# A vision tower on one core: the first half strip of the image loaded in two parts by columns, with the attention weights between them, and eight unread products ahead of it in place of 16

## The chip, the cores and the metric

The kernel runs on one core of a Trainium2 chip. A core has TensorE (PE, matrix products; its weight loads are shown as PEld), VectorE (DVE), ScalarE (ACT), GpSimd (POOL) and SyncE (SP, which here issues the DMAs), and 16 DMA engines that carry what SP and ACT issue. The metric is the time of one execution on the device in microseconds (us), lower is better. What is compared is the median of several runs; the profile is of one more execution.

## What is computed

64 images of 3 x 224 x 224 in float32 are cut into patches of 16 x 16 (196 places, 768 values each), projected to 128 features, sent through one attention block and one block of six experts. Cut to what matters here:

```python
patches = img.reshape(B, C, Hp, p, Wp, p).transpose(0, 2, 4, 1, 3, 5).reshape(B, S, C * p * p)
h = jnp.einsum('bsk,ek->bse', patches, w) + b
h = h + attention(layernorm(h), Wq, Wkv, Wo)      # over the first axis: the 64 images, 8 heads of 64, causal
h = h + experts(layernorm(h), router_w, W1, b1, W2, b2)   # top 2 of 11 routes over 6 experts
```

The attention runs along the axis of the images, for each of the 196 places by itself.

## The kernel before

**Tiles.** A row of patches (16 pixel rows, 14 places) is a strip. Two strips are in work at once: partitions 0 to 63 of xbuf hold the 64 images of the upper strip, 64 to 127 those of the lower. xbuf has two halves by columns (HALF_W = 7 places, 112 pixels, each), each with its own semaphore, x_in[0] and x_in[1]. A tile is one place column of both strips (128 rows: 2 places x 64 images), and two tiles make a duo. Duo 0 is places 0 and 1, duo 1 is 2 and 3, duo 2 is 4 and 5, and duo 3 is place 6 (left half) and place 7 (the first of the right half).

**Steps.** The first phase is a pipeline over 49 duos and one over the steps n = -3 to 50 (steps, line 105). Every engine has its own list for a step. VectorE packs a duo's patches out of xbuf (pack, line 1091), PE transposes them (turn_x, 785), ScalarE takes the transposes (xT), PE projects (project, 797), VectorE adds the bias to h0, takes the statistics and makes z, and PE goes on with keys, values and scores of the attention. The second phase, the experts, runs over 32 pairs of images from about 720 us.

**The start.** SyncE's queue holds, in order: six DMAs for the left half of xbuf (load_x(sp, 0, 0), three channels for each strip, each 64 images x 16 pixel rows, one packet of 112 floats = 448 bytes for each), wq, wk, wv (packets of 512 bytes), wo (2048 bytes), and six DMAs for the right half. ScalarE issues the patch weights tw_raw and the bias. PE first transposes tw_raw (line 764), then multiplies 16 times the identity by the mask into a bank that nobody reads (768), and waits then in turn_x for VectorE's packed patches. A product of 128x512 in float32 is shown as two passes, so the 16 are 32 in the trace. turn_weights (773) waits for all four attention weights, between the transposes and the projection of duo 1.

**Waits on x.** pack waits for a half of xbuf at that half's first place, so duo 0 waits for all six DMAs of the left half (96 counts of x_in[0]) and duo 3 for the six of the right one at its second tile. Duos 0 and 1 are packed at once, duo 2 at the end of step -1, after woT and the means and variances of duo 1 and ahead of the Newton steps that make z of it (newton_step, 1072). Later strips are loaded piece by piece (load_for, 409), each after a wait of SyncE on the packing that frees its half.

Of the kernel before, what the change touches and what calls it, by code (L numbers as in the profile page):

```python
# [28 lines left out]
IMAGES, CHANNELS, SIDE, PATCH = 64, 3, 224, 16  # L29
# [22 lines left out]
HALF_W = GRID // 2  # L52
# [46 lines left out]
def until(eng, sem, value):  # L99

    if not isinstance(value, int) or value > 0:
        eng.wait_ge(sem, value)
# [44 lines left out]
def build(nc, x, tok_w, tok_b, wq, wkv, wo, router_w, w1, b1, w2, b2, part_w, out):  # L147
    h1_dram = nc.dram_tensor("h1_dram", (IMAGES, PLACES, D), F32, kind="Internal").ap()
    ctx = ExitStack()
    with ctx:  # L150
        def sb(name, shape, dt=F32, at=ctx):
            return at.enter_context(nc.sbuf_tensor(name, shape, dt))

        def sem(name):
            return ctx.enter_context(nc.semaphore(name))
# [21 lines left out]
        xbuf = sb("xbuf", [P, 2, CHANNELS * PATCH, HALF_W * PATCH], at=one)  # L177
# [77 lines left out]

        tw_in, bias_in, attn_w_in, mlp_w_in = sem("tw_in"), sem("bias_in"), sem("attn_w_in"), sem("mlp_w_in")
        x_in = [sem("x_in0"), sem("x_in1")]
        consts, zeroed, prep_pe, prep_ev, prep_hi, prep_lo = \
            sem("consts"), sem("zeroed"), sem("prep_pe"), sem("prep_ev"), sem("prep_hi"), sem("prep_lo")

# [34 lines left out]
        def load_piece(eng, r, half, piece):  # L295


            a, c = piece // CHANNELS, piece % CHANNELS
            src = x[:, :, bass.ds((2 * r + a) * PATCH, PATCH), half * HALF_W * PATCH:(half + 1) * HALF_W * PATCH]
            eng.dma_start(xbuf[a * IMAGES:(a + 1) * IMAGES, half, c * PATCH:(c + 1) * PATCH, :],  # L300
                          src[:, c, :, :]).then_inc(x_in[half], 16)

        def load_x(eng, r, half):
            for piece in range(2 * CHANNELS):
                load_piece(eng, r, half, piece)
        X_DMAS = 2 * CHANNELS * 16
# [43 lines left out]

        @block.sync
        def _(sp):
            load_x(sp, 0, 0)
            for dst, src in ((wq_raw, wq), (wk_raw, wkv[0:HEADS * DH, :]), (wv_raw, wkv[HEADS * DH:2 * HEADS * DH, :])):
                sp.dma_start(dst[:, :, :], src.rearrange("(t p) j -> p t j", p=P)).then_inc(attn_w_in, 16)
            sp.dma_start(wo_raw[:, :], wo).then_inc(attn_w_in, 16)
            load_x(sp, 0, 1)

            sp.wait_ge(zeroed, 5)
# [49 lines left out]
            def load_for(m, piece):  # L409

                half = {HALF_W // 2: 0, HALF_W - 1: 1}.get(m.k % HALF_W)
                if half is not None and more(m):
                    load_piece(sp, m.k // HALF_W + 1, half, piece)
# [339 lines left out]
        def _(pe):  # L753
# [10 lines left out]
                    mm = pe.transpose(bank[i][:, k * P:(k + 1) * P], tw_raw[:, (3 * i + k) * P:(3 * i + k + 1) * P], ident[:, :])  # L764
                mm.then_inc(prep_pe, 1)

            for i in range(16):
                pe.matmul(bank[3][:, :], ident[:, :], mask[:, :, :].rearrange("p h k -> p (h k)"), start=True, stop=True)
            pe.wait_ge(prep_ev, 2)

# [282 lines left out]
        def _(dve):  # L1053
# [37 lines left out]
            def pack(m, e, h):  # L1091


                t = m.tile(e)
                c, w = t // HALF_W % 2, t % HALF_W
                rows = slice(h * CHANNELS * PATCH // 2, (h + 1) * CHANNELS * PATCH // 2)
                if h == 0 and w == 0:
                    dve.wait_ge(x_in[c], m.turn * X_DMAS + X_DMAS * (m.k // HALF_W + 1))
                until(dve, xT_ready, m.count(4, 2 * e + h - 3))
                dve.tensor_copy(patch[:, e, rows, :], xbuf[:, c, rows, w * PATCH:(w + 1) * PATCH]).then_inc(packed, 1)  # L1100

# [52 lines left out]
            def step(n):  # L1154
# [22 lines left out]
                if emb.first():  # L1177
                    for e in range(2):
                        for h in range(HALVES):
                            pack(n.plus(3), e, h)  # L1180
# [19 lines left out]
                if n.plus(3).real() and not emb.first():  # L1200
                    for e in range(2):
                        for h in range(HALVES):
                            pack(n.plus(3), e, h)
# [212 lines left out]
```

## Time and profile before

| | us |
|---|---|
| median of 3 runs | 1028.73 |
| lowest and highest of them | 1028.32 and 1029.69 |
| profiled execution | 1029.91 |
| its span, first to last instruction | 1028.10 |
| TensorE busy in the span | 995.9 (97%) |
| VectorE, ScalarE, GpSimd busy | 718.4, 708.4, 226.9 |
| mean granted clock of TensorE | 0.985 |

The profile has a page (busy times, the chain of work that ended last, the costliest groups) and views of the trace: instructions in order of time, single lines, DMA traffic in a stretch. Times in them count from the span's first instruction. In a row of the timeline stand the start, the time covered, engine, line, operation, the tiles (out<-in), shapes and count, and in brackets the idle time of the engine before it and what ended it. A DMA issue (SPq) is the time that the queue took to hand the transfer over; when its data are there is told as "DMA to landing", from the start of the issue.

### The profile page before, as it was taken

To read this page: it belongs to the slowest core of one execution; us is meant where nothing else is said; L and a number is where in the kernel's file an instruction comes from. 1 tells how busy PE (TensorE), PEld (TensorE's weight loads), DVE (VectorE), ACT (ScalarE), POOL (GpSimd) and SP (SyncE) were. 2 spreads that over 40 slices of the span, in tenths; PEclk is the share of its full clock that TensorE was granted. 3 is DMA by queue.
4 is the path that set the end of the run, shared out by engine and by line. 5 is a ranking of instruction groups with operands and counts; after the bars stand their busy time and mean duration, and the time that the engine had idled before them with its cause. 6 is when DMAs were issued, how large, how long until landed. Compare 5 with 4: busy or idle time off the path is not lost.

```text
span 1028.1 us, 32859 instructions
## 1 busy us (share of the span) xinstructions
PE 995.9 (97%) x12553; PEld 935.8 (91%) x12553; DVE 718.4 (70%) x2226; ACT 708.4 (69%) x1525; POOL 226.9 (22%) x255
## 2 busy tenths in 40 slices
PE   8899999999999999999999999984999999999998
PEld 4799999999999999999999999983999999999997
DVE  0666666676666666766666777766688888888887
ACT  1566676666666676667666776672788888888885
POOL 3133322323333322223333223233000000000000
PEclk9999999999999999999999999996799999999999
DMA  9634323443342334233323330001011111111111
GB/s 186 94 78 104 70 61 81 105 84 67 68 84 51 69 79 81 49 84 79 71 47 75 78 61 13 13 12 27 7 41 49 48 42 36 47 47 47 35 44 50
DMA packets 114658, 63.34 MB, mean 62 GB/s; under 512 B 90940, under 2 KB 114265, under 8 KB 114521
## 3 DMA queue, kind: packets, MB, share of 16 engines
q1 hardware_dynamic: 114232, 60.98, 27.9%
q8 instruction: 95, 1.56, 0.7%
q10 hardware_dynamic: 288, 0.46, 0.2%
q14 instruction: 43, 0.34, 0.1%
HBM read 48.58 MB, written 12.85 MB: 60 GB/s over the span
## 4 chain that ended last, share of the span: by engine, by line
PE 95%; DVE 2%; ACT 1%; issue 1%; POOL 0%; DMA 0%; DVEq 0%; ACTq 0%
PE bank L806 12%; PE bank L755 10%; PE bank L757 10%; PE bank L756 10%; PE bank L902 9%; PE bank L793 6%; PE s_ps L866 5%; PE bank L889 5%; PE bank L876 4%; PE bank L1011 4%; PE bank L853 3%; PE s_ps L757 2%; PE s_ps L755 2%; PE s_ps L756 2%; PE bank L854 2%; PE bank L855 2%
## 5 line engine op out<-in xcount | busy, mean ns | idle before, releaser
L706 ACT ACTIVATE g<-bank,b_col 128x392 f32<-128x392 f32 x256 | 150.8, 589 | 54.1 <-PE bank L757 45.0
L507 POOL TENSOR_TENSOR sm<-sm,smax 128x512 f32<-128x512 f32 x98 | 100.2, 1043 | 396.7 <-DVE smax L1130 396.7
L1313 DVE TENSOR_TENSOR g_lo<-g,g_hi 128x392 fp32r<-128x392 f32 x192 | 108.6, 566 | 54.8 <-ACT g_hi L714 52.2
L635 ACT ACTIVATE pT<-bank 128x512 f32<-128x512 f32 x98 | 58.4, 596 | 120.6 <-PE bank L876 120.6
L806 PE MATMUL bank<-twT,xT 128*128 128x128 f32 x1176 | 140.0, 275 | 1.4 <-ACT xT L589 1.3
L806 PEld LDWEIGHTS bank<-twT,xT 128*128 128x128 f32 x1176 | 135.4, 192 | 2.3 <-ACT xT L589 1.5
L613 ACT ACTIVATE qk<-bank 128x512 f32<-128x512 f32 x196 | 113.3, 595 | 12.7 <-PE bank L757 1.5
L514 POOL TENSOR_TENSOR pe_<-pe_,sinv 128x512 f32<-128x512 f32 x98 | 100.2, 1043 | 93.3 <-DVE sinv L1136 93.3
L755 PE MATMUL bank<-zT_hi,qk_hi 128*128 128x256 f32 x392 | 114.7, 293 | 0.9 <-DVE zT_lo L1171 0.9
L757 PE MATMUL bank<-zT_lo,qk_hi 128*128 128x256 f32 x392 | 110.7, 282 | 0.0
L756 PE MATMUL bank<-zT_hi,qk_lo 128*128 128x256 f32 x392 | 110.6, 282 | 0.0
L755 PE MATMUL bank<-zp_hi,w_hi 128*128 128x392 f32 x256 | 109.4, 427 | 0.0
L589 ACT ACTIVATE xT<-bank 128x384 f32<-128x384 f32 x196 | 85.6, 495 | 24.0 <-PE bank L793 22.8
L604 ACT ACTIVATE oT<-bank 128x512 f32<-128x512 f32 x98 | 53.3, 596 | 65.6 <-PE bank L889 65.6
L902 PE MATMUL bank<-woT,oT 128*128 128x128 f32 x784 | 97.3, 278 | 0.7 <-ACT oT L604 0.7
L1144 DVE TENSOR_TENSOR h<-bank,h 128x128 f32<-128x128 f32 x98 | 24.0, 287 | 101.2 <-PE bank L902 101.2
L902 PEld LDWEIGHTS bank<-woT,oT 128*128 128x128 f32 x784 | 93.0, 195 | 1.0 <-ACT oT L604 0.9
L757 PE MATMUL bank<-zp_lo,w_hi 128*128 128x392 f32 x256 | 88.5, 346 | 0.0
L756 PE MATMUL bank<-zp_hi,w_lo 128*128 128x392 f32 x256 | 87.8, 343 | 0.0
L1123 DVE TENSOR_TENSOR sm<-s_ps,mask 128x512 f32<-128x512 f32 x98 | 63.1, 685 | 34.2 <-PE s_ps L866 34.2
L793 PE MATMUL bank<-ident,patch 128*128 128x128 f32 x588 | 79.9, 273 | 1.2 <-DVE patch L1100 1.2
L546 POOL COPY ewp<-ewall 128x12 f32 (+1 forms) x32 | 14.2, 445 | 291.7 <-DVE y L1339 271.0
(154 smaller groups left out, 2353.8 us busy)
## 6 DMA issues: line engine op xcount, KB each, us to landing
xbuf<-in_x SPq DMA_DIRECT2D x84, 448.0 KB, 5.0
h_dram<-h SPq DMA_DIRECT2D x98, 64.0 KB, 2.1
h_in<-h_dram SPq DMA_DIRECT2D x64, 98.0 KB
out<-o_sb SPq DMA_DIRECT2D x64, 98.0 KB
w_raw<-in_L_ffn_W SPq DMA_DIRECT2D x2, 511.5 KB
w_raw<-in_L_ffn_W SPq DMA_DIRECT2D x2, 448.0 KB
tw_raw<-in_L_tok_w ACTq DMA_DIRECT2D x1, 384.0 KB, 3.5
wq_raw<-in_L_attn_Wq SPq DMA_DIRECT2D x1, 256.0 KB, 8.7
```

Source lines behind the costliest of these rows:

```text
L507: pool.tensor_tensor(sm[:, e, :, :], sm[:, e, :, :], smax[:, e, :].unsqueeze(2).to_broadcast([P, HEADS, IMAGES]), ALU.subtract).then_inc(s ...
L514: pool.tensor_tensor(pe_[:, e, :, :], pe_[:, e, :, :], sinv[:, e, :].unsqueeze(2).to_broadcast([P, HEADS, IMAGES]), ALU.mult).then_inc(p_r ...
L589: act.activation(xT[:, e, 3 * h:3 * h + 3, :], xT_ps[e][h][:, 0:3 * P].rearrange("p (k t) -> p k t", t=P), ACT.Copy).then_inc(xT_done, 1)
L613: act.activation(qk[:, i % 2, t:t + 2, :, :, :].rearrange("p t a e k -> p t (a e k)"), kq_ps[i][:, :].rearrange("p (t x) -> p t x", x=2 * ...
L706: act.activation(g[:, ring(j, s, halves, 4), :], bank[ring(j, s, halves, 3)][:, 0:PT], ACT.Gelu, bias=b1_col[:, t:t + 1]).then_inc(gelu_do ...
L755: pe.matmul(o, a_hi, b_hi, start=start, stop=False)
L756: pe.matmul(o, a_lo, b_hi, start=False, stop=False)
L757: return pe.matmul(o, a_hi, b_lo, start=False, stop=stop)
L793: mm = pe.transpose(xT_ps[e][h][:, k * P:(k + 1) * P], patch[:, e, row:row + ROWS8, :].rearrange("p r c -> p (r c)"), ident[:, :])
L806: mm = pe.matmul(h_ps[:, e * D:(e + 1) * D], xT[:, e, k, :], twT[:, k, :], start=(k == 0), stop=(k == KT - 1))
L902: mm = pe.matmul(y_ps[:, e * D:(e + 1) * D], oT[:, e, t, :], woT[:, t, :], start=(t == 0), stop=(t == PAIRS - 1))
L1313: dve.tensor_tensor(g_lo[:, b, :], g[:, b, :], g_hi[:, b, :].bitcast(F32), ALU.subtract).then_inc(g_ready, 1)
```

## The change

The left half of the first strip is loaded in two parts by columns: places 0 to 3 (64 floats, 256 bytes a packet) first, with a semaphore of its own, x_first; then the four attention weights; then places 4 to 6 (48 floats, 192 bytes a packet), which count on x_in[0]; then the right half as before. Each part has six DMAs of 1024 packets. VectorE waits for x_first at tile 0, for x_in[0] at tile 4 (duo 2) and for x_in[1] at tile 7 as before. Of the unread products on PE eight are left. Later strips are loaded and waited for as before.

```diff
@@ -255,6 +255,7 @@
         x_in = [sem("x_in0"), sem("x_in1")]
+        x_first = sem("x_first")
@@ -300,6 +301,17 @@
+        FIRST = 4
+
+        def load_first(eng, lo, hi, landed):
+
+
+            for a in range(2):
+                src = x[:, :, a * PATCH:(a + 1) * PATCH, lo * PATCH:hi * PATCH]
+                for c in range(CHANNELS):
+                    eng.dma_start(xbuf[a * IMAGES:(a + 1) * IMAGES, 0, c * PATCH:(c + 1) * PATCH, lo * PATCH:hi * PATCH],
+                                  src[:, c, :, :]).then_inc(landed, 16)
+
@@ -350,10 +362,11 @@
-            load_x(sp, 0, 0)
+            load_first(sp, 0, FIRST, x_first)
             for dst, src in ((wq_raw, wq), (wk_raw, wkv[0:HEADS * DH, :]), (wv_raw, wkv[HEADS * DH:2 * HEADS * DH, :])):
                 sp.dma_start(dst[:, :, :], src.rearrange("(t p) j -> p t j", p=P)).then_inc(attn_w_in, 16)
             sp.dma_start(wo_raw[:, :], wo).then_inc(attn_w_in, 16)
+            load_first(sp, FIRST, HALF_W, x_in[0])
             load_x(sp, 0, 1)
@@ -764,7 +777,7 @@
-            for i in range(16):
+            for i in range(8):
                 pe.matmul(bank[3][:, :], ident[:, :], mask[:, :, :].rearrange("p h k -> p (h k)"), start=True, stop=True)
             pe.wait_ge(prep_ev, 2)
@@ -1094,8 +1107,10 @@
-                if h == 0 and w == 0:
-                    dve.wait_ge(x_in[c], m.turn * X_DMAS + X_DMAS * (m.k // HALF_W + 1))
+                if h == 0 and w == 0 and m.first():
+                    dve.wait_ge(x_first, X_DMAS)
+                elif h == 0 and w == (FIRST if c == 0 and m.k < HALF_W else 0):
+                    dve.wait_ge(x_in[c], X_DMAS * (m.k // HALF_W + 1))
```

SyncE's queue at the start of the program, before (xbuf is the strip, wq_raw to wo_raw the attention weights; the last of the seven in the last but one row is the first piece of the next strip):

```order
L300 DMA xbuf<-in_x 64x16x112 x6
L355 DMA wq_raw<-in_L_attn_Wq 128x4x128
L355 DMA wk_raw<-in_L_attn_Wkv 128x4x128
L355 DMA wv_raw<-in_L_attn_Wkv 128x4x128
L356 DMA wo_raw<-in_L_attn_Wo 128x512
L300 DMA xbuf<-in_x 64x16x112 x7
L403 DMA h_dram<-h 64x256 x2
```

And the same queue now:

```order
L312 DMA xbuf<-in_x 64x16x64 x6
L367 DMA wq_raw<-in_L_attn_Wq 128x4x128
L367 DMA wk_raw<-in_L_attn_Wkv 128x4x128
L367 DMA wv_raw<-in_L_attn_Wkv 128x4x128
L368 DMA wo_raw<-in_L_attn_Wo 128x512
L312 DMA xbuf<-in_x 64x16x48 x6
L301 DMA xbuf<-in_x 64x16x112 x7
L416 DMA h_dram<-h 64x256 x2
```

The six DMAs ahead of the weights have become shorter in their rows, and six more stand between wo_raw and the right half.

VectorE around the packing of duo 2, before (woT is the transposed output weight, moments are means and variances, newt and rstd the Newton steps):

```order
L1070 COPY woT<-bank 128x512 [waits prep_pe]
L1197 BN_AGGR moments<-stats 128x2 [waits stats1_done]
L1197 BN_AGGR moments<-stats 128x2
L1100 COPY patch<-xbuf 128x384 [waits xT_ready] x4
L1077 SCALAR_TENSOR_TENSOR newt<-moments,guess 128x2 [waits guess_done]
```

And now:

```order
L1083 COPY woT<-bank 128x512 [waits prep_pe]
L1212 BN_AGGR moments<-stats 128x2 [waits stats1_done]
L1212 BN_AGGR moments<-stats 128x2
L1115 COPY patch<-xbuf 128x384 [waits xT_ready,x_in0]
L1115 COPY patch<-xbuf 128x384 [waits xT_ready] x3
L1090 SCALAR_TENSOR_TENSOR newt<-moments,guess 128x2 [waits guess_done]
```

The order is the same; the first of the four copies now waits for x_in0 too.

## Rows read from the trace of the kernel before

**Rows 1.** The page, part 4: the chain that ended last, by engine.

```profile
PE 95%; DVE 2%; ACT 1%; issue 1%; POOL 0%; DMA 0%; DVEq 0%; ACTq 0%
```

**Rows 2.** The chain in order of time, 0 to 23 us: start, duration, what.

```profile
4.44 1.51 PE bank L764 x6
5.95 15.75 PE bank L768 x32
21.71 1.31 PE bank L793 x12
```

**Rows 3.** Timeline of DVE and of PEld, 20 to 28 us.

```profile
20.84 2.58 DVE L1100 COPY patch<-xbuf 128x384 f32<-128x384 f32 x8 [20.84 <-DMA xbuf<-in_x]
...
21.32 1.46 PEld L793 LDWEIGHTS bank<-ident,patch 128*128 128x128 f32 x12 [0.44 <-issue]
...
26.74 0.47 PEld L776 LDWEIGHTS s_ps<-ident,wq_raw 128*128 128x128 f32 x4
```

**Rows 4.** Single DMA issues of SyncE (duration in ns, start), landing; its waits.

```profile
L300 SPq DMA_DIRECT2D xbuf<-in_x x1: 647/647/647, 1.7 to 1.7; - x1
...
L300 SPq DMA_DIRECT2D xbuf<-in_x x1: 2386/2386/2386, 10.3 to 10.3; - x1
...
DMA to landing us min/median/max: 10.4/10.4/10.4
...
L356 SPq DMA_DIRECT2D wo_raw<-in_L_attn_Wo x1: 1637/1637/1637, 17.7 to 17.7; - x1
...
DMA to landing us min/median/max: 6.9/6.9/6.9
...
L300 SPq DMA_DIRECT2D xbuf<-in_x x1: 3802/3802/3802, 29.5 to 29.5; - x1
...
DMA to landing us min/median/max: 11.0/11.0/11.0
...
SPq L424 <- DVE patch L1100: 15.8, 1, 15.8
```

**Rows 5.** DMA traffic from 7 to 19 us.

```profile
DMA packets 4852, 2.15 MB, mean 179 GB/s; under 512 B 4747, under 2 KB 4852, under 8 KB 4852
```

**Rows 6.** DMA traffic, 20.4 to 21.9 (attention weights) and 90.2 to 91.2 (expert weights).

```profile
DMA packets 838, 0.44 MB, mean 295 GB/s; under 512 B 29, under 2 KB 820, under 8 KB 838
...
DMA packets 246, 0.35 MB, mean 345 GB/s; under 512 B 4, under 2 KB 245, under 8 KB 245
```

**Rows 7.** DMA traffic, 51.0 to 51.5: one transfer of x alone.

```profile
DMA packets 342, 0.15 MB, mean 306 GB/s; under 512 B 342, under 2 KB 342, under 8 KB 342
```

**Rows 8.** DMA traffic by queue, 0 to 6.8: packets, MB, share of the engines.

```profile
q1 hardware_dynamic: 1292, 0.57, 35.9%
```

**Rows 9.** Timeline of PEld: weight loads of the unread products.

```profile
9.16 0.34 PEld L768 LDWEIGHTS bank<-mask,ident 128*128 128x128 f32 x1 [0.52 <-issue]
...
10.39 0.19 PEld L768 LDWEIGHTS bank<-mask,ident 128*128 128x128 f32 x1 [0.24 <-issue]
```

**Rows 10.** Timeline of DVE, 37 to 53: packing of duos 2 and 3, and after.

```profile
37.20 1.13 DVE L1100 COPY patch<-xbuf 128x384 f32<-128x384 f32 x4
...
47.93 1.14 DVE L1100 COPY patch<-xbuf 128x384 f32<-128x384 f32 x4
49.77 0.16 DVE L1077 SCALAR_TENSOR_TENSOR newt<-moments,guess 128x2 f32<-128x2 f32 x1 [0.70 <-ACT guess L584]
...
52.37 1.29 DVE L1123 TENSOR_TENSOR sm<-s_ps,mask 128x512 f32<-128x512 f32 x2 [1.41 <-PE s_ps L866]
```

**Rows 11.** Timeline of PE, and busy times by stretch with PEclk, end of the first phase.

```profile
686.35 0.66 PE L876 MATMUL bank<-ident,pe_ 128*128 128x128 f32 x4 [2.31 <-POOL pe_ L514]
...
698.57 0.66 PE L876 MATMUL bank<-ident,pe_ 128*128 128x128 f32 x4 [2.31 <-POOL pe_ L514]
...
698.00:702.00 4.00, 1.97 (x16) 1.36 (x20) 2.44 (x7) 1.58 (x4) 4.00 (x4) 0.67 0.10 23
```

## The prediction

> **What bounds the kernel now.** I read the page first. The chain that ended last lies on PE for 95% of the span [rows 1]. So whatever moves the first real product earlier moves the end by the same amount, unless something that comes in later catches up. The chain in order of time shows what stands ahead of that first product [rows 2]: six transposes from 4.44, then 15.75 us of products of L768 (the unread ones), and at 21.71 the transposes of x at L793. The unread products lie on the chain only in form. VectorE's first copy out of xbuf starts at 20.84 after 20.84 us of waiting for the DMA, takes about 0.33 us (2.58 for 8), and the first weight load of L793 stands at 21.32 [rows 3]. The data were there at about 21.2 and the products ended at 21.7, so the load of x is what counts, and the unread products cost at most 0.2 to 0.3 us.
>
> The load is a matter of DMA throughput. The six transfers are issued from 0.83, the last one at 10.31, and that one lands 10.4 us later, at 20.71 [rows 4]. In between the DMA engines are full: 4852 packets in 12 us, nearly all of 448 bytes, 179 GB/s [rows 5]. One engine of 16 thus spends 16 x 12 / 4852 = 39.6 ns on a packet.
>
> **First part of x.** The number of packets stays (six DMAs of 1024, 384 for each engine) but a packet has 256 bytes in place of 448. No packet of that size is in the trace, so its price is bounded. From below: in proportion to the bytes, 39.6 x 4/7 = 23 ns. From above: the same 39.6 ns whatever the size. Rows between: the weights' packets of 512 bytes go at 838 in 1.5 us, 16 x 1500 / 838 = 28.6 ns each; those of 1364 bytes at 246 in 1.0 us, 65 ns each [rows 6]. The two make a line of 0.043 ns per byte and 7 ns per packet. It doesn't fit the 448-byte packets (it would give 26 ns), which pay something more, but the fixed part of 7 ns is the only one that rows show. I take 7 ns as fixed and the other 33 ns of the 448-byte packet as proportional: 7 + 33 x 256/448 = 26 ns, and for 192 bytes 7 + 33 x 192/448 = 21 ns. Further evidence that a packet need not cost 40 ns: a later x transfer that runs alone moves 342 packets of 448 bytes in its 0.5 us, 23 ns each [rows 7].
>
> The saving is 384 x (39.6 - 26) = 5.2 us if the DMAs are the limit all the time. They are not at first: up to 6.8 queue 1, which carries x, moved 1292 packets [rows 8]: over the 6 us since the first issue 215 a microsecond, where full engines do 404 [rows 5], so there the price of a packet was not the limit. On the other 6144 - 1292 = 4852 the saving is 4852/16 x 13.6 ns = 4.1 us. I take 4.6, between the two: x's first part lands at 16.1.
>
> **Unread products.** Eight of the 16 go, that is 16 of the 32 passes. The weight loads between them take 0.34 us with 0.52 idle before each up to 9.16, so one pass in 0.86 us, and 0.19 with 0.24 at 10.39, one in 0.43 us [rows 9]: 1.2 GHz, then 2.4 GHz, though the column of the granted clock shows full speed all along. The early five passes stay slow, the 16 fast ones go, 16 x 0.43 = 6.9 us, and PE ends them at 21.7 - 6.9 = 14.8. Then it is idle until the transposes can start, 16.1 + 0.5 = 16.6: 1.8 us. That the products no longer end after the data gives 0.2 us. So the first real product comes 4.6 + 0.2 = 4.8 us earlier.
>
> **The rest of the load.** The four weight transfers stay right behind the first part. Before, the last of them was issued at 17.73 and landed 6.9 us later, at 24.6, which is 3.9 after x [rows 4]; PE wanted them at 26.74, 5.9 after x [rows 3]. Both move together and 2 us of cover stay. Cost nothing.
>
> Behind them come six new DMAs (6144 packets of 192 bytes), on the same SyncE queue and ahead of the right half strip. They take 384 x 21 ns = 8.1 us of all engines (bounds 384 x 17 = 6.5 and 384 x 39.6 = 15.2). They land at 16.1 + 3.9 + 8.1 = 28.1. The new wait for them stands before VectorE's copies of the third duo, which started at 37.20 [rows 10] and now at 32.4: 4.3 us of cover. Behind that wait stand the Newton steps and z, so without cover it would count one for one, and it would be reached at 384 x p = 12.4, p = 32 ns.
>
> The right half strip is pushed back too. Before, its last DMA was issued at 29.45 and landed 11.0 later, at 40.4 [rows 4]. Now it lands at 40.4 - 4.6 + 8.1 = 43.9. It is asked for by the third of the four copies that began at 47.93, so at 48.5 before and 43.7 now: late by 0.2. VectorE has slack there: it idles 0.70 us for ScalarE's guess at 49.77, finishes z at 52.37 - 1.41 = 50.96 and waits there for the scores [rows 10]. So a landing up to 50.6 - 4.8 = 45.8 costs nothing, and 1.9 us of that are left.
>
> SyncE's six more issues cost nothing: unhindered one takes 0.65 us, and after the last load the queue waited 15.8 us for a copy of VectorE [rows 4]. All later loads hang on such waits, so they move with the rest.
>
> **Sum.** -4.6 - 0.2 + 0 + 0 = -4.8 us. On the profiled execution: span 1028.1 to 1023.3, its own time 1029.91 (1.8 outside the span) to 1025.1. The median of the runs is 1028.73, 1.2 under the profiled one; from it the forecast is **1023.9 us**.
>
> The Trainium skill (DMA: Bandwidth & Descriptors, section "Why small descriptors are slow (HBM only)") says that each packet adds about three cycles to one cycle for every 32 bytes. By that rule a 448-byte packet takes 17 cycles, one of 256 bytes 11 and one of 192 bytes 9; scaled to the measured 39.6 ns this estimate gives 26 and 21 ns, and the same sum. No row here shows a packet under 448 bytes in a stream.
>
> **Rivals.** *A packet costs the same, whatever it carries.* Then the split buys nothing and adds 15.2 us of DMA work. The first part lands at 20.7 as before. The right half strip lands at 40.4 + 15.2 = 55.6 where the slack ends at 50.6: **slower by 5.0, 1033.7**. PE's idle 14.8 to 21.3 may let its clock fall, but that hides in the same wait. For it: 448 bytes cost more (39.6) than 512 (28.6), so short packets carry some surcharge that isn't bytes. Against it: the 23 ns of [rows 7]. The turning point, with one price p for both parts: gain 0.34 x (39.6 - p) + 0.2, loss 0.384 x (p - 26.6), even at p = 33 ns. The same would come about if descriptors were generated at 2.5 us per DMA; the unhindered issue of 0.65 us [rows 4] speaks against that.
>
> The Trainium skill (DMA: Bandwidth & Descriptors, section "Specifications") says that below 512 bytes a DMA engine does read-modify-write. By this page the 448-byte packets already pay it, which agrees with 39.6 against 28.6 ns; whether such a second access costs by the bytes or a fixed wait, it doesn't say; the fixed wait would be the case in between, which follows.
>
> *In between.* The 448-byte packet stands 13.6 ns above the line through the longer ones. If that is a fixed wait of every short packet, 256 bytes cost 18 + 14 = 32 ns and 192 bytes 15 + 14 = 29: gain 0.34 x 7.6 + 0.2 = 2.8, loss 0.384 x 2.4 = 0.9, 1026.8. With p from 30 to 36 ns for both the gain of 1.4 to 3.5 us meets a loss of 1.3 to 3.6, and the wait of the third duo begins to count from 32. **No change, 1028.7 within 2.**
>
> *The clock falls in PE's new idle stretch.* At the end of the first phase PE idles 2.31 us before 686.35 and the four transposes after it take 0.66 us; it idles 2.31 us again before 698.57, also 0.66, but in the stretch from 698 to 702, with PE busy for half of it, the granted clock is down to 0.67 [rows 11]. My gap is 1.8 us, with full work before and after. If the clock did fall, the nearest row for the price is the slow stretch at the start, from 4.44 [rows 2] to about 9.9 [rows 9]: 5.5 us, of which half is lost, 2.7. **1026.6.**
>
> **How the numbers follow.** Forecast 0.74 (with p anywhere from 21 to 29), clock 0.05, in between 0.11, same price 0.10. A measurement of this kernel can tell about 0.2%, 2.1 us, from no change. The forecast and half of the clock's case are faster by more: 0.77. Same (the rest of it, and most of in between) 0.13, slower 0.10. The range: the lower end is the byte-proportional price with the DMAs as limit from the start, 384 x 17.0 = 6.5, and 0.2, so 1022.0; the upper end takes in the clock's case and the better half of the one in between, 1028.9. Left out: the same price (0.10), a third of in between (0.04), and 0.05 below.
>
> **What would show it.** Right: the first copy out of xbuf at about 16.2 in place of 20.84; the unread products end at 14.8 and PE idles about 1.8 us; the DMA rate while only the first part runs about 157 GB/s at 615 packets a microsecond; no wait of VectorE at the third duo, none or under 1 us at the fourth; everything from 50 us on moved by 4.8. Wrong: the first copy later than 18; a wait for xbuf of over 2 us near 44; weight loads of L793 and L806 of 0.34 us or twice their spacing; or a saving at 30 us that is gone at 60.

## The result, and the profile after

| | before | after |
|---|---|---|
| median of the runs, us | 1028.80 | 1021.72 |
| lowest and highest, us | 1028.32 and 1029.69 | 1021.49 and 1023.63 |
| profiled execution, us | 1029.91 | 1021.49 |
| its span, us | 1028.1 | 1019.5 |

The ratio is 0.9933, 95% interval 0.9919 to 0.9947: 7.1 us faster where 4.8 were forecast, and 0.3 us below the range. Two more comparisons of the same pair on other occasions (below) gave 0.9934 and 0.9937. One execution among all that follow (two queues, 1114.94 us at a mean granted clock of 0.841) was slow throughout and is left out of its ratio.

The chain in order of time, 0 to 60 us, of the kernel after (compare [rows 2]; line numbers are 13 higher in PE's part):

```profile
4.40 1.51 PE bank L777 x6
5.92 8.89 PE bank L781 x16
14.81 0.12 issue
14.93 1.51 PE bank L806 x12
```

The unread products end at 14.81, as forecast, and the first real ones start 0.12 us later. They had stood at 21.71 in the chain and at 21.54 in PE's own timeline: 6.6 us earlier by the latter, not 4.8. VectorE's timeline of the kernel after shows why, and shows the two later waits on x (compare [rows 3] and [rows 10]):

```profile
14.42 2.41 DVE L1115 COPY patch<-xbuf 128x384 f32<-128x384 f32 x8 [14.42 <-DMA xbuf<-in_x]
...
30.60 1.13 DVE L1115 COPY patch<-xbuf 128x384 f32<-128x384 f32 x4
...
41.33 0.59 DVE L1115 COPY patch<-xbuf 128x384 f32<-128x384 f32 x2
42.28 0.63 DVE L1115 COPY patch<-xbuf 128x384 f32<-128x384 f32 x2 [0.35 <-DMA xbuf<-in_x]
43.17 0.16 DVE L1090 SCALAR_TENSOR_TENSOR newt<-moments,guess 128x2 f32<-128x2 f32 x1 [0.26 <-ACT guess L597]
...
45.78 1.29 DVE L1138 TENSOR_TENSOR sm<-s_ps,mask 128x512 f32<-128x512 f32 x2 [1.41 <-PE s_ps L879]
```

The first copy starts at 14.42, 6.4 us sooner than at 20.84. This is the earliest of eight profiles with the same first part: over all of them it starts between 14.42 and 15.22, so 5.6 to 6.4 us sooner, 6.1 in the mean. The copies of the third duo (30.60) don't wait for the second part. The fourth duo waits 0.35 us for the right half strip, and that costs nothing: before the scores VectorE idles 1.41 us as it did. At 45.78 it is 6.6 us ahead of the 52.37 of [rows 10], so the gain of the start is whole there.

DMA traffic of the kernel after, 0 to 6.8 by queue, then from 7 to 12 (256-byte packets) and from 19 to 24 (192-byte packets), against [rows 8] and [rows 5]:

```profile
q1 hardware_dynamic: 2279, 0.58, 53.9%
...
DMA packets 3314, 0.84 MB, mean 167 GB/s; under 512 B 3314, under 2 KB 3314, under 8 KB 3314
...
DMA packets 3968, 0.76 MB, mean 152 GB/s; under 512 B 3968, under 2 KB 3968, under 8 KB 3968
```

Two things are to be read. The price of a packet is 16 x 5000 / 3314 = 24.1 ns for 256 bytes and 16 x 5000 / 3968 = 20.2 ns for 192 (forecast 26 and 21). And up to 6.8 us queue 1 moved 2279 packets where before it had moved 1292, and the same 0.58 MB (0.57 before). The other profiles agree: 1302 packets and 0.58 MB for 448 bytes, 1820 and 0.58 for 320 bytes, 2131 to 2350 and 0.54 to 0.59 for 256 bytes.

The span fell by 8.6 us, 2.0 more than the start. Nearly all of that comes after the first phase. Its last products of woT stand in PE's timeline, before and after, at:

```profile
704.48 3.78 PE L902 MATMUL bank<-woT,oT 128*128 128x128 f32 x16 [0.72 <-ACT oT L604]
```

```profile
697.64 3.78 PE L915 MATMUL bank<-woT,oT 128*128 128x128 f32 x16 [0.72 <-ACT oT L617]
```

That is 6.8 us apart, and the other 1.8 follow behind them. Busy times of PE by stretch, with the granted clock in the column behind the busy time, of the kernel before:

```profile
690.00:700.00 10.00, 6.66 (x159) 0.97 0.06 15
700.00:710.00 10.00, 7.28 (x86) 0.50 0.01 3
710.00:720.00 10.00, 1.64 (x7) 0.50 0.19 53
720.00:730.00 10.00, 9.22 (x34) 0.50 0.01 2
```

and after:

```profile
690.00:700.00 10.00, 6.08 (x83) 0.63 0.07 15
700.00:710.00 10.00, 3.21 (x15) 0.50 0.20 54
710.00:720.00 10.00, 6.69 (x27) 0.51 0.00 0
720.00:730.00 10.00, 10.00 (x54) 1.00 0.01 2
```

In both, PE runs at 1.2 GHz for a long stretch between the phases. After, the clock is back by 720 where before it was still down at 730, which is more than the 6.6 us by which the work had moved. Whether that belongs to the change is what several of the experiments ask.

### The profile page after: what moved, and what is told of

It reads as the page before. It is cut to its first block, busy times and chain, and to the rows that moved or that the text cites. A ratio compares the mean times of both kernels' runs of the same rounds, so it can differ in the third digit from the quotient of the medians.

```text
span 1019.5 us, 32834 instructions
## 1 busy us (share of the span) xinstructions
PE 987.8 (97%) x12537; PEld 931.4 (91%) x12537; DVE 717.6 (70%) x2226; ACT 708.2 (69%) x1525; POOL 227.2 (22%) x255
## 3 DMA queue, kind: packets, MB, share of 16 engines
q1 hardware_dynamic: 120472, 60.98, 28.6%
## 4 chain that ended last, share of the span: by engine, by line
PE 95%; DVE 2%; ACT 1%; issue 1%; POOL 0%; DMA 0%; DVEq 0%; ACTq 0%
PE bank L819 13%; PE bank L768 10%; PE bank L770 10%; PE bank L769 10%; PE bank L915 9%; PE bank L806 6%; PE s_ps L879 5%; PE bank L902 5%; PE bank L889 4%; PE bank L1024 4%; PE bank L866 3%; PE s_ps L770 2%; PE s_ps L768 2%; PE s_ps L769 2%; PE bank L867 2%; PE bank L868 2%
```

## The experiments

Ratios are to runs of the kernel before on the same chip. Theory A: x lands some 6 us sooner, that moves the start, and the removed products only make room for it. Rivals are named where they come in.

**The load alone.** The change with all 16 unread products.

```diff
-            for i in range(8):
+            for i in range(16):
```

> The load in two parts as in the change, but all 16 unread products. Theory A (the gain is the earlier landing of x, and the eight products taken away only make room for it): the first copy out of xbuf starts at 14.4 as with the whole change, but PE ends the unread products at 21.6 and the first transposes of x start at 21.4 to 21.6, so the end is where it was: 1028.8 within 1. Rival B (what counts after the start is the later traffic or something else that the split load frees): faster than before by 2 or more in spite of the products.

Measured: ratio 0.9992 (0.9981 to 1.0003), no change. Timelines of DVE and PE:

```profile
15.00 1.17 DVE L1115 COPY patch<-xbuf 128x384 f32<-128x384 f32 x4 [15.00 <-DMA xbuf<-in_x]
```

```profile
20.86 1.47 PE L806 MATMUL bank<-ident,patch 128*128 128x128 f32 x12
```

x was there at 15.0 and PE came to it at 20.9, when the products had ended (0.7 us sooner than in the profile before, and the ratio's 0.8 us is no more than that). The split load by itself is worth nothing that can be told from noise, and nothing later in it helps: B falls.

**The products alone.** The kernel before with eight unread products.

```diff
-            for i in range(16):
+            for i in range(8):
```

> The load as before, eight unread products in place of 16. Theory A: x lands at 20.7 as before, the first transposes start 0.2 earlier, so 1028.6; if PE's idle stretch of 6.5 us (14.8 to 21.3) lets its clock fall, the next products run at half speed for some microseconds and it is slower by 1 to 3. Rival C (the unread products are the bound, as the chain shows them, 15.75 us of it): faster by 6.6, 1022.

Measured: slower, ratio 1.0025 (1.0015 to 1.0036), 2.6 us. PE's timeline and busy times by stretch (PE, PEld, DVE, ACT, POOL, then the granted clock):

```profile
21.39 2.79 PE L793 MATMUL bank<-ident,patch 128*128 128x128 f32 x12 [7.15 <-DVE patch L1100]
23.97 3.80 PE L806 MATMUL bank<-twT,xT 128*128 128x128 f32 x24
```

```profile
21.00:24.00 3.00, 2.61 (x13) 2.64 (x14) 2.13 (x7) 1.40 (x3) 0.00 (x0) 0.50 1.17 245
24.00:27.00 3.00, 3.00 (x20) 3.00 (x20) 0.36 (x1) 0.56 (x2) 0.00 (x0) 0.67 1.19 178
```

After 7.15 us of idle the clock is at half, and the same twelve transposes take 2.79 us in place of 1.47. So the unread products were not what bounded the start (C falls); they kept the clock up while x was on its way. Each half of the change is useless or harmful alone, and together they gain 7 us.

**Ten products.**

```diff
-            for i in range(8):
+            for i in range(10):
```

> The change with ten unread products in place of eight: PE ends them 2 x 0.86 = 1.7 us later, at 16.5, with x ready since 14.75. Theory A with a shift that is carried one for one: 1021.7 + 1.7 = 1023.4. Theory D (part of the 7.1 comes from where the idle stretch between the phases falls against the clock's changes, not from the start): the start moves by 1.7 but the end by something else, between 0.5 and 3.5, and the time at which the clock comes back (719.8 with the change, 730.1 before) doesn't move by 1.7.

Measured: 0.9949 (0.9931 to 0.9967), so 1.6 us behind the change by the ratios. The transposes started at 16.13, 1.2 us later than at 14.93; not 1.7: the 20 passes took 10.6 us here, where the 16 of the change took 9.1 in its first profile, and the transposes followed them without the gap of 0.12. In its trace the clock at the end of the first phase stood at half for one unbroken stretch, as in the change's first profile. A holds within the interval; D is not decided by it.

**Two queues.** The lower strip's first part from ScalarE's queue.

```diff
-            load_first(sp, 0, FIRST, x_first)
+            load_first(sp, 0, FIRST, x_first, (0,))     # SyncE: partitions 0 to 63
+            load_first(act, 0, FIRST, x_first, (1,))    # ScalarE, behind tok_bias: 64 to 127
```

> The change, but the three DMAs of the first part for the lower strip (partitions 64 to 127) are issued by ScalarE behind tw_raw and the bias, those of the upper strip (0 to 63) by SyncE as before. Theory A (a packet has its price wherever it goes, 24 ns for 256 bytes): same packets, same engines, x lands at 14.3 as with the change, 1021.7 within 1. Theory E (what makes x packets dear is that each DMA writes only half of the partitions; two streams to both halves at a time would be cheaper): the rate while both run is well over 650 packets a microsecond, x lands at 11 to 13, but the eight unread products hold PE until 14.8 so that the end hardly moves; the right half strip lands earlier by the same 1 to 3 us.

Measured: 0.9975 (0.9965 to 0.9985), 4.3 us behind the change by the ratios. DMA traffic from 7 to 12, and VectorE's and PE's timelines:

```profile
DMA packets 3319, 0.90 MB, mean 179 GB/s; under 512 B 3073, under 2 KB 3319, under 8 KB 3319
```

```profile
17.67 2.20 DVE L1116 COPY patch<-xbuf 128x384 f32<-128x384 f32 x7 [17.67 <-DMA xbuf<-in_x]
...
18.18 1.93 PE L807 MATMUL bank<-ident,patch 128*128 128x128 f32 x12 [3.85 <-DVE patch L1116]
19.91 4.09 PE L820 MATMUL bank<-twT,xT 128*128 128x128 f32 x24
```

3319 packets in 5 us with both strips in flight, 3314 with one: E falls, half of the partitions at a time is not what makes the packets dear. What neither theory had: SyncE's queue was now free to hand over the weights at once (wq from 4.11 in place of 9.12), and they ran among ScalarE's half of x, which landed at 17.6 in place of 14.3. That the delay is theirs is read from this order and not tried by itself. PE idled 3.85 us and its clock went to half again (24 products in 4.09 us, 2.84 in the change).

**The change again**, on another occasion beside the next three.

> The change itself, on the chip of the next three. Theory A: 0.9930 of before within 0.0015 (7.1 us), of which 6.6 are the earlier start. Theory D (a part is luck in where the clock's changes fall): the ratio may come out between 0.991 and 0.995 on another chip, while the first transposes of x stand at 14.9 as before.

Measured: 0.9934 (0.9914 to 0.9954). Its four executions are 1021.52, 1021.56, 1023.85 and 1024.40. PE's timeline has the first transposes 0.24 us later than in the first profile:

```profile
15.17 1.50 PE L806 MATMUL bank<-ident,patch 128*128 128x128 f32 x12 [1.41 <-DVE patch L1115]
```

and yet the span is 1022.6, 3.1 us longer than 1019.5. The stretches of PE with the granted clock:

```profile
680.00:690.00 10.00, 9.75 (x175) 0.83 0.01 2
690.00:700.00 10.00, 5.51 (x85) 0.69 0.07 15
700.00:710.00 10.00, 4.42 (x22) 0.67 0.20 54
710.00:720.00 10.00, 5.38 (x23) 0.50 0.00 0
720.00:730.00 10.00, 10.00 (x46) 0.77 0.01 2
```

Same kernel, same start, and the clock falls earlier, comes back for a while and returns for good only after 720. So the place of these stretches differs from execution to execution, and with it the span, by up to 3 us. The 2.0 us beyond the start in the first pair of profiles come from the same place, and the profile before was itself 1.1 us above the median of its kernel.

**The second part twice.** Six more DMAs of 192-byte packets into a buffer that nobody reads, ahead of the right half.

```diff
+        xtra = sb("xtra", [P, CHANNELS * PATCH, 3 * PATCH], at=one)
...
             load_first(sp, FIRST, HALF_W, x_in[0])
+            load_more(sp)            # the same six loads again, into xtra
             load_x(sp, 0, 1)
```

> The change, and between the second part of the left half and the right half six more DMAs of the same shape (192-byte packets) into a buffer that nobody reads: 384 x 20.1 ns = 7.7 us of DMA work. The right half strip then lands at 42.3 + 7.7 = 50.0 in place of 42.3. Theory A with the slack as the prediction had it (VectorE can wait for it until 1.76 us ahead of its next work for the scores, which stands at 45.78, so until 44.0): 6.0 slower than the change, 1027.7. Rival F (the slack is larger, since PE needs these patches only at 50.1): under 3 slower. Rival G (no slack, each microsecond after 41.9 counts): 8.1 slower.

Measured: 1.0008 (0.9995 to 1.0020), 7.6 us behind the change by the ratios. Timeline of VectorE:

```profile
41.80 0.59 DVE L1124 COPY patch<-xbuf 128x384 f32<-128x384 f32 x2
51.59 0.63 DVE L1124 COPY patch<-xbuf 128x384 f32<-128x384 f32 x2 [9.19 <-DMA xbuf<-in_x]
53.23 1.28 DVE L1147 TENSOR_TENSOR sm<-s_ps,mask 128x512 f32<-128x512 f32 x2
```

The right half landed at 51.6, 1.6 later than I had put it: the extra six took more than the 7.7 us that I gave them (from 25 to 33 us 5875 packets, so 16 x 8000 / 5875 = 21.8 ns each and not 20.1). The scores' work moved from 46.01 (the change on the same chip) to 53.23, 7.2 us. By the slack of the prediction it should move by 51.6 - (46.01 - 1.76) = 7.3. So the slack is right to 0.1 us, F and G fall, and this is the rival of the prediction made to happen: an earlier start (first copy at 14.88) given back whole by the strip behind it. Here too a long wait (from 50 to 58 us the mean clock is 0.63) adds about a microsecond.

**Five places first.**

```diff
-        FIRST = 4
+        FIRST = 5
```

> The change with five places in the first part (320-byte packets) and two in the second (128 bytes). A packet's price on the line through the measured ones (192 bytes 20.1, 256 bytes 24.1, 448 bytes 39.6 ns): 29 for 320 and 16 for 128. The first part lands 384 x 5 ns = 1.9 later, at 16.2; PE idles from 14.8 to 16.8; all the rest shifts, 1.9 slower than the change, 1023.6. If the price were proportional to the bytes alone (28.3 and 11.3 ns): 1.6 slower, and the right half strip would land 1.7 sooner. If it were fixed up to some size: no difference in landing, 1021.7.

Measured: 0.9975 (0.9963 to 0.9986). VectorE's first copy, and the DMA traffic from 7 to 12 (320 bytes) and from 21.5 to 24.5 (128 bytes):

```profile
16.89 2.42 DVE L1115 COPY patch<-xbuf 128x384 f32<-128x384 f32 x8 [16.89 <-DMA xbuf<-in_x]
```

```profile
DMA packets 2706, 0.85 MB, mean 171 GB/s; under 512 B 2706, under 2 KB 2706, under 8 KB 2706
...
DMA packets 3359, 0.43 MB, mean 143 GB/s; under 512 B 3359, under 2 KB 3359, under 8 KB 3359
```

The first copy stands 2.2 us later than the 14.66 of the change on the same chip, which is the 1.9 of the line and a little. The prices are 16 x 5000 / 2706 = 29.6 ns for 320 bytes and 16 x 3000 / 3359 = 14.3 for 128: no fixed price up to some size. By the ratios it is 4.2 us behind the change. Of these 2.2 are the start; VectorE's work for the scores stands at 48.26 against 46.01, 2.25 later, so the other 2 come after that, and I didn't find them apart from the clock, whose pattern in this profile is that of the slower executions of the change. All seven executions lie between 1025.63 and 1027.60, so this isn't one unlucky execution. Whether a start at another time shifts the clock's stretches for good stays open here.

**Products between the phases.**

```diff
+            for i in range(3):
+                pe.matmul(bank[2][:, 0:2 * P], ident[:, :], w1_raw[:, 0, 0:2 * P], start=True, stop=True)
             pe.wait_ge(prep_ev, 4)
...
+            for i in range(3):
+                pe.matmul(bank[2][:, 0:2 * P], ident[:, :], w1_raw[:, 0, 0:2 * P], start=True, stop=True)
             pe.wait_ge(route_vec, 13)
```

> The change, and on PE three unread products of 128x256 after the last transposes of the first phase (idle 3.4 us there before the product of zsum) and three more ahead of the wait for the gates (idle 3.2 us): 2.6 us each at half clock, so inside the idle time. Nothing is computed otherwise. Theory D (the clock stands at half for 27 to 31 us between the phases, and how early it comes back is worth a microsecond or two): it comes back 3 to 7 us sooner than at 719.8, 1.5 to 3.5 faster than the change, 1018 to 1020. Theory A alone (the clock there is the same for all and plays no part in the difference): within 0.5 of the change.

Measured: 0.9933 (0.9914 to 0.9952), against the change's 0.9934: no difference that can be seen, where D had forecast 1.5 to 3.5 us. In its profile the mean clock from 720 to 730 us is 0.92, between the 1.00 and 0.77 of the two profiles of the change: filling only the two last idle places didn't bring the clock back sooner. That speaks neither for D nor against it, so the next pair holds the clock up from before its fall.

**The change in five rounds, and the clock held.** The second has unread products in the idle places of the last three steps too.

```diff
+            def hold(count):
+                pe.wait_ge(mlp_w_in, MLP_DMAS * 16)
+                for i in range(count):
+                    pe.matmul(bank[2][:, 0:2 * D], ident[:, :], w1_raw[:, 0, 0:2 * D], start=True, stop=True)
...
+                if n.k == DUOS + 1:
+                    hold(5)
                 if last.real():
                     turn_z2(last)
...
+                elif n.real():
+                    hold(5)
                 if n.real():
                     turn_p(n, 0)
+                if n.k == DUOS - 1:
+                    hold(1)
...
+            hold(7)
             pe.wait_ge(prep_ev, 4)
...
+            hold(7)
             pe.wait_ge(route_vec, 13)
```

> The change itself, timed in more rounds beside the next one. Theory A with the start moved by 6.2 to 6.6: 0.9936 to 0.9940 of before once the clock's luck is averaged; the executions of one kernel then spread over 2 to 3 us, in which the traces differ only by when the clock falls and comes back around the end of the first phase. Theory D in its strong form (the change also shifts the clock's stretches for good, worth 0.5 us or more): 0.9932 or lower.

> The change, and unread products of 128x256 on PE in the idle places from the last three steps of the first phase up to the gates (5, 5, 1 and 5 in the steps, 7 before the product of zsum, 7 before the wait for the gates), meant to keep PE busy so that its clock stays at full speed between the phases. Nothing is computed otherwise. In the traces of the change half speed lasts 27 to 31 us there. Theory D: where it doesn't fall at all, the products from 692 to 724 run at full speed, 3 to 6 us faster than the change, 1016 to 1019, and the spread of the executions shrinks under 1 us. Rival: the chain there runs through other engines (VectorE's sums and gates) and the unread products come in PE's way, no gain or up to 2 slower.

Measured: the change 0.9937 (0.9923 to 0.9950), 1022.87, its executions from 1022.18 to 1024.19. The clock held: 0.9876 (0.9861 to 0.9891), 1017.20, from 1016.66 to 1017.94. Stretches of PE in the latter:

```profile
690.00:700.00 10.00, 8.10 (x107) 1.00 0.07 15
700.00:710.00 10.00, 8.47 (x41) 1.00 0.20 54
710.00:720.00 10.00, 8.67 (x50) 1.00 0.01 2
720.00:730.00 10.00, 10.00 (x55) 1.00 0.01 2
```

The clock doesn't fall there at all, and it is 5.7 us faster than the change beside it, within D's 3 to 6. The spread shrinks from 2.0 to 1.3 us, not under 1 as forecast, and that over five and four executions only. So half speed between the phases costs the change some 6 us. That what it costs in one execution makes most of the spread fits both runs but is not shown apart from them. This version beats both kernels, 12.7 us faster than before.

## Why the prediction was wrong

**What bounds it:** right. The first real product waits for x, and x for the DMAs; the two halves of the change alone (0.9992 and 1.0025) show that the products in the chain were there in form only.

**The saving on the first part:** this is the step that failed, a term of the sum of the wrong size. I put it at 4.6, between 5.2 and 4.1, and it measured 6.4 (20.84 to 14.42), or 6.1 in the mean of eight profiles. Two errors add up. The price was 24.1 ns and not 26, which is 0.6 us on the 4852 packets of the lower value. And I read the 1292 packets up to 6.8 us as a limit in packets, for which the smaller packet would bring nothing. The trace after has 2279 there in the same 0.58 MB. Whatever limits that stretch, the bytes moved in it stayed the same, so shorter packets got through it in proportion: 987 more of them, worth 1.5 us at 24.1 ns. With the counts of the two traces the working closes: before, 6144 - 1292 = 4852 packets at 404 a microsecond, 12.0 us; after, 6144 - 2279 = 3865 at 663, 5.8 us; the difference is 6.2. The value of 4.1 took no gain from the beginning at all, the upper one of 5.2 took one at the price of 26 ns, and 4.6 half of that; with 24.1 ns the upper one is 384 x 15.5 = 6.0. The lower end of the range, 1022.0, used a byte-proportional price for every packet, 6.5 + 0.2, which bounds the measured 6.4 + 0.2. That the median came out 0.3 below it has another reason: nothing was left in the range for where the clock's stretches fall. In that sense the miss of the range was luck, and the miss of the term was not.

**The unread products:** right. They end at 14.81 (forecast 14.8); the 0.2 us for them is the difference between 6.4 and 6.6. That the 14.8 was met is partly luck: in the second profile of the change the same 16 passes ended at 13.8, which moved nothing, since PE waits for x. The idle stretch was 0.12 and 1.41 us in these two profiles (forecast 1.8), and the clock didn't fall.

**Weights:** right. The last landed at 18.3, 4.0 behind x; PE wanted them at 20.2, as PEld's timeline shows:

```profile
20.16 0.47 PEld L789 LDWEIGHTS s_ps<-ident,wq_raw 128*128 128x128 f32 x4
```

**Second part and right half:** right in kind. They landed at 25.7 and 42.3 (forecast 28.1 and 43.9), the wait of the third duo is nil, that of the fourth 0.35 and free. The slack behind it, until 1.76 us before the scores, was measured to 0.1 us with the second part doubled.

**The whole start shift reaches the end:** right at 50 us (6.6), and beyond that only as a mean. The forecast treated the stretch between the phases as constant. It isn't: half speed there costs some 6 us, and spans of the change with nearly the same start differ by up to 3 us. The first comparison had 7.1 for the medians, the later ratios 0.9934 and 0.9937 give 6.8 and 6.5. The 6.4 to 6.6 of the start explain all three within their intervals; that the change shifts the clock's stretches for good is neither shown nor needed. The other runs test the one-for-one shift too. Set beside the ratio is how much earlier VectorE's row for the scores, the one at 52.37 in [rows 10], stands in each profile:

| run | the scores' row, us earlier | the ratio, us faster |
|---|---|---|
| the change, three times | 6.6, 6.4, 6.5 | 6.9, 6.8, 6.5 |
| ten products | 5.4 | 5.3 |
| five places first | 4.1 | 2.6 |
| two queues | 1.7 | 2.6 |
| the load alone | 0.7 | 0.8 |
| the second part twice | -0.9 | -0.8 |
| the products alone | -2.1 | -2.6 |

With the second part twice the slow clock from 50 to 58 us makes it -1.8 soon after. All but one agree within a microsecond. Five places first falls short by 1.5, beyond its interval, and that is open.

**The rivals:** a fixed price per packet is ruled out (14.3, 20.2, 24.1, 29.6, 39.6 ns for 128, 192, 256, 320, 448 bytes in a full stream, some 0.08 ns a byte and 4 to 5 fixed), and with it the fixed wait of 14 ns of the case in between. The rule of about three cycles beside one for each 32 bytes, from the Trainium skill (DMA: Bandwidth & Descriptors, section "Why small descriptors are slow (HBM only)"), gave 26 and 21 for 256 and 192: the trace has 24.1 and 20.2, so its fixed part is a little too large here. The clock in PE's idle stretch did not fall with the change, but it fell where x came much later than the products: after 3.85 us of idle with two queues and after 7.15 with the products cut alone; with five places first the idle 2.81 us left it up. From the first transposes of x to the second ones it took 5.7 us with two queues and 6.2 with the products cut alone, against 4.0, so the loss was 1.6 and 2.2 us where 2.7 was priced.

## What to carry to other kernels

When a load is cut so that its first part lands sooner, look at the bytes, not at the number of packets: here, with packets of 128 to 448 bytes, time went nearly with the bytes, from the first microseconds on. Filler products ahead of such a load are tuned to it; shorten both together, since one without the other gains nothing or loses. And look whether a pipeline's drain lets TensorE's clock fall: here the filler there was worth nearly as much as the whole change.

## What the runs showed of the hardware

- With six or more transfers of x handed over one behind the other, packets of 448 bytes cost 39.6 ns on an engine, more than the weights' packets of 512 bytes (28.6), and from 128 to 448 bytes the price is close to a line (14.3 to 39.6). It is not a matter of size alone: the same 448-byte packets in a transfer that ran by itself took 23 ns [rows 7], and why the stream is dearer was not tested. Two streams to the two halves of the partitions moved 3319 packets in 5 us, one stream 3314.
- Up to 6.8 us the queue of x moved 0.54 to 0.59 MB, whether in 1292, 1820 or 2131 to 2350 packets. What limits them there stays open.
- Spans of one kernel whose starts differ by 0.24 us differ by 3.1 us, with the half-speed stretches between the phases in other places (1019.5 and 1022.6 for the change); with the clock held at full speed four executions lie within 1.3 us.
- DMAs handed over on two queues ran among each other: with half of x on ScalarE's queue the weights behind the other half no longer waited for it, and x landed 3 us later.
- TensorE's clock was still at full speed after 0.12, 1.41 and 2.81 us of idle at the start, and went to half after 3.85 and 7.15 us (twelve transposes in 1.93 and 2.79 us in place of 1.5).
